# Router set-up moved into tile 0, loads reordered, w12 units dealt anew, biases placed earlier

### What is the reference?

```python
x = x + xattn(layernorm(x), ctx, mask, W, diagonal)      # relu(x W), relu(ctx W), softmax over 77, times ctx
h = layernorm(x)
y1 = _ln(h + _mha(h, ...), ln1_g, ln1_b)                 # attention between the 2 rows l = 0, 1
gates = softmax(y1 @ wg); idx = argmax(gates)            # top-1, loc = place among the tokens of that expert
disp[idx * cap + loc] = y1                               # dropped where loc >= cap
h_e = disp @ w1 + b1 ; y_e = h_e @ w2 + b2               # no function between the two products
y2 = _ln(y1 + gate * y_e[slot], ln2_g, ln2_b)
x = x + y2
```

### What was edited?

The ring's pairs, x and the weights are loaded in another order, with other waits between them; x of tiles 2 and 3 has its own transfer. The biases that were stored repeated over 128 columns are stored as single columns and broadcast by the matmul's operand, and the diagonal joins the same transfer. The router set-up uses another PSUM bank and stands in tile 0's steps. Tile 0 has no w12 units, the others 12 each (10 or 9 before) up to tile 7. VectorE's expert loop has another order. Two bias matmuls stand ahead of the last router_places, and the last b12_sums behind the first transposes of expert rows.

```diff
--- before.py
+++ after.py
@@ -24,16 +24,16 @@
 NEG = -10000.0
 
 C_ID, C_TOK, C_REV, C_SGN, C_PLACE, C_END = 0, 128, 144, 160, 176, 208
-K_G1, K_BQ, K_WG, K_BV, K_BO, K_BE1, K_END = 0, 2, 10, 26, 282, 538, 794
+K_G1, K_BQ, K_WG, K_BV, K_BO, K_BE1, K_DIAG, K_END = 0, 2, 10, 26, 28, 30, 32, 34
 R_BO, R_G1, R_BE1, R_G2, R_BE2 = range(5)
 
 
-UNITS = [(8, 8, 0)] + [(2, 6, 2)] * 5 + [(2, 5, 2)] * 2 + [(2, 10, 4), (8, 4, 16)]
+UNITS = [(0, 0, 0), (4, 6, 2), (4, 6, 2), (4, 4, 4), (4, 6, 2), (4, 6, 2), (4, 6, 2), (4, 4, 4), (4, 8, 4), (8, 4, 16)]
...
@@ -167,7 +166,7 @@
             return 16 * (e // 2 + 1)
 
         def ld(j):
-            return min(j, 2)
+            return (0, 1, 2, 2, 3, 3, 3, 3)[j]
 
         def bc(t):
             return t.unsqueeze(1).broadcast_to([P, L, D])
@@ -180,21 +179,26 @@
             sp.dma_start(x_ft[:, 0], x_fm[:, 0]).then_inc(s_xf[0], 16)
             sp.dma_start(x_sb[:, 0], x_tok[:, 0]).then_inc(s_xt[0], 16)
             sp.wait_ge(s_xf[0], 16)
+            sp.dma_start(wn_sb, wnat).then_inc(s_wn, 16)
+            sp.dma_start(win_sb[:, :, 0:3 * D], win).then_inc(s_win, 16)
             sp.dma_start(x_ft[:, 1], x_fm[:, 1]).then_inc(s_xf[1], 16)
             sp.dma_start(x_sb[:, 1], x_tok[:, 1]).then_inc(s_xt[1], 16)
-            sp.dma_start(ring[:, 0].rearrange("p w t d -> p (w t d)"), w12in[0]).then_inc(s_w[0], 16)
-            sp.dma_start(k_sb, cols).then_inc(s_k, 16)
-            sp.dma_start(win_sb[:, :, 0:3 * D], win).then_inc(s_win, 16)
-            sp.dma_start(wn_sb, wnat).then_inc(s_wn, 16)
             sp.dma_start(wo_sb[:, :, 0:D], wo).then_inc(s_wo, 16)
             sp.dma_start(rows[:, :, :].rearrange("p r d -> p (r d)"), rows_in.partition_broadcast(P)).then_inc(s_rows, 16)
+            sp.dma_start(x_ft[:, 2:4], x_fm[:, 2:4]).then_inc(s_xf[2], 16)
+            sp.dma_start(x_sb[:, 2:4], x_tok[:, 2:4]).then_inc(s_xt[2], 16)
+            sp.wait_ge(s_win, 16)
+            sp.dma_start(ring[:, 0].rearrange("p w t d -> p (w t d)"), w12in[0]).then_inc(s_w[0], 16)
             sp.dma_start(b1c[:, :, :].rearrange("p t e -> p (t e)"), b1t).then_inc(s_b1, 16)
-            sp.dma_start(ring[:, 1].rearrange("p w t d -> p (w t d)"), w12in[1]).then_inc(s_w[1], 16)
-            sp.dma_start(x_ft[:, 2:NJ], x_fm[:, 2:NJ]).then_inc(s_xf[2], 16)
-            sp.dma_start(x_sb[:, 2:NJ], x_tok[:, 2:NJ]).then_inc(s_xt[2], 16)
             sp.wait_ge(s_zb, 1)
             sp.dma_start(b12p[0:32, :, :].rearrange("p e d -> p (e d)"), b2.partition_broadcast(32)).then_inc(s_b2, 16)
+            sp.wait_ge(s_rows, 16)
+            sp.dma_start(ring[:, 1].rearrange("p w t d -> p (w t d)"), w12in[1]).then_inc(s_w[1], 16)
+            sp.wait_ge(s_w[0], 16)
+            sp.dma_start(x_ft[:, 4:NJ], x_fm[:, 4:NJ]).then_inc(s_xf[3], 16)
+            sp.dma_start(x_sb[:, 4:NJ], x_tok[:, 4:NJ]).then_inc(s_xt[3], 16)
             sp.wait_ge(s_zero, 1)
+            sp.wait_ge(s_w[1], 16)
             for e in range(E):
                 sp.dma_start(xdisp[e * CAP:(e + 1) * CAP].rearrange("(p r) d -> p (r d)", p=P), zero).then_inc(s_zd, 16)
 
@@ -366,7 +370,7 @@
         @block.scalar
         def _(act):
             act.dma_start(ctxT[:, :, :], ctx_fm).then_inc(s_ctx, 16)
-            act.dma_start(diag_sb[:, :], diagc).then_inc(s_diag, 16)
+            act.dma_start(k_sb, cols).then_inc(s_k, 16)
             act.dma_start(cst[:, :], cst_in).then_inc(s_cst, 16)
             act.dma_start(ctx_sb[:, :, :], ctx_nat).then_inc(s_ctxn, 16)
 
@@ -470,6 +474,8 @@
                     oT_copy(k - 1)
                 if k == NJ + 1:
                     base_norm(NJ - 1)
+                    act.wait_ge(s_eps, 2)
+                    act.activation(nmr[:, 0, :], mhalf[:, :], ACT.Sqrt, bias=epst[:, 0:1], scale=-1.0).then_inc(s_sd, 1)
                 w12_copies(k, 2)
 
             def xeT_copy(e):
@@ -480,8 +486,6 @@
                 act.wait_ge(s_var["z"], e + 1)
                 act.activation(sdz[:, e, :], mvz[:, e, :, 1], ACT.Sqrt, bias=epst[:, 0:1]).then_inc(s_sd, 1)
 
-            act.wait_ge(s_eps, 2)
-            act.activation(nmr[:, 0, :], mhalf[:, :], ACT.Sqrt, bias=epst[:, 0:1], scale=-1.0).then_inc(s_sd, 1)
             for e in range(3):
                 xeT_copy(e)
             for e in range(E):
@@ -628,36 +632,37 @@
 
             def b12_add(e):
                 dve.wait_ge(s_bp, e + 1)
-                dve.tensor_tensor(b12p[:, e, :], PP[:, 1, 0:D] if e < E - 3 else TB[:, 0:D], b12p[:, e, :], ALU.add).then_inc(s_b12, 1)
-
-            stats_x(0)
+                dve.tensor_tensor(b12p[:, e, :], TB[:, 0:D] if E - 3 <= e < E - 1 else PP[:, 1, 0:D], b12p[:, e, :], ALU.add).then_inc(s_b12, 1)
+
             dve.wait_ge(s_wm, 1)
             dve.tensor_tensor(wc[:, :, :], wx_sb[:, :, :], QB[:, 0:D].unsqueeze(1).broadcast_to([P, 2, D]), ALU.subtract).then_inc(s_wc, 1)
-            dve.wait_ge(s_diag, 16)
+            dve.wait_ge(s_k, 16)
             dve.wait_ge(s_x2p, 1)
             for c in range(2):
-                last = dve.tensor_scalar(x2n[:, c, :], KV[:, c * L * S2:(c + 1) * L * S2], 0.0, diag_sb[:, c:c + 1], ALU.max, ALU.mult)
+                last = dve.tensor_scalar(x2n[:, c, :], KV[:, c * L * S2:(c + 1) * L * S2], 0.0, k_sb[:, K_DIAG + c:K_DIAG + c + 1], ALU.max, ALU.mult)
             last.then_inc(s_x2n, 1)
+            stats_x(0)
             dve.wait_ge(s_mask, 16)
             dve.tensor_scalar(nmask[:, :, :].rearrange("p l s -> p (l s)"), mask_i[:, :], 1.0, -NEG, ALU.subtract, ALU.mult).then_inc(s_nm, 1)
             dve.wait_ge(s_nm, 1)
 
-            def setup_early():
-                dve.wait_ge(s_k, 16)
-                for c in range(2):
-                    last = dve.tensor_scalar(g1wg[:, c, :], k_sb[:, K_WG + c * E:K_WG + (c + 1) * E], k_sb[:, K_G1 + c:K_G1 + c + 1], None, ALU.mult)
-                last.then_inc(s_gw, 1)
-                dve.wait_ge(s_cst, 16)
-                dve.tensor_copy(placec[:, :], cst[:, C_PLACE:C_PLACE + 32]).then_inc(s_pc, 1)
-
-            def setup_late():
+            dve.wait_ge(s_k, 16)
+            for c in range(2):
+                last = dve.tensor_scalar(g1wg[:, c, :], k_sb[:, K_WG + c * E:K_WG + (c + 1) * E], k_sb[:, K_G1 + c:K_G1 + c + 1], None, ALU.mult)
+            last.then_inc(s_gw, 1)
+            dve.wait_ge(s_cst, 16)
+            dve.tensor_copy(placec[:, :], cst[:, C_PLACE:C_PLACE + 32]).then_inc(s_pc, 1)
+
+            def setup_gate():
                 dve.wait_ge(s_gw, 1)
                 dve.wait_ge(s_gm, 1)
-                dve.tensor_tensor(win_sb[:, :, 3 * D:3 * D + E], VB[:, 0:E].unsqueeze(1).broadcast_to([P, 2, E]), g1wg[:, :, :], ALU.subtract).then_inc(s_G, 1)
-                dve.tensor_copy(win_sb[:, :, 3 * D + E:WIN], VB[:, 16:24].rearrange("p (c h) -> p c h", c=2)).then_inc(s_kM, 1)
-                dve.tensor_scalar(nbwg[:, :], VB[:, 32:40], -1.0, None, ALU.mult).then_inc(s_bw, 1)
+                dve.tensor_tensor(win_sb[:, :, 3 * D:3 * D + E], PP[:, 1, 0:E].unsqueeze(1).broadcast_to([P, 2, E]), g1wg[:, :, :], ALU.subtract).then_inc(s_G, 1)
+                dve.tensor_copy(win_sb[:, :, 3 * D + E:WIN], PP[:, 1, 16:24].rearrange("p (c h) -> p c h", c=2)).then_inc(s_kM, 1)
+                dve.tensor_scalar(nbwg[:, :], PP[:, 1, 32:40], -1.0, None, ALU.mult).then_inc(s_bw, 1)
+
+            def setup_out_gate():
                 dve.wait_ge(s_wgp, 1)
-                dve.tensor_copy(wo_sb[:, :, D:GC], VB[:, 48:64].rearrange("p (c e) -> p c e", c=2)).then_inc(s_woG, 1)
+                dve.tensor_copy(wo_sb[:, :, D:GC], PP[:, 1, 48:64].rearrange("p (c e) -> p c e", c=2)).then_inc(s_woG, 1)
 
             def setup_bo2():
                 dve.wait_ge(s_b2p, 1)
@@ -673,8 +678,6 @@
                     diff(k - 1)
                 if k < NJ:
                     shift_max(k)
-                if k == 0:
-                    setup_early()
                 if k >= 2:
                     stats_y(k - 2)
                     gained_y(k - 2)
@@ -684,10 +687,12 @@
                     nlogits(k - 2)
                     choose(k - 2)
                     normed_y(k - 2)
+                if k == 0:
+                    setup_gate()
                 if k < NJ:
                     residual(k)
                 if k == 0:
-                    setup_late()
+                    setup_out_gate()
                 if 1 <= k <= NJ:
                     scored(k - 1)
                 if 1 <= k <= NJ:
@@ -759,18 +764,17 @@
             for e in range(E + 2):
                 if e < E:
                     expert_sum(e)
+                if e >= 2:
+                    gained(e - 2)
                 if 1 <= e <= E:
                     inverse_deviation(e - 1)
+                if e >= 2:
+                    expert_out(e - 2)
+                if 1 <= e <= E:
+                    minus_mean_rstd(e - 1)
                 if e < E:
                     sum_stats(e)
-                if 1 <= e <= E:
-                    minus_mean_rstd(e - 1)
```

(79 more changed lines are left out.)

### Where does the old version spend its time?

One profiled execution on the slowest core, in us unless ns is written; L12 is line 12 of the kernel. 1 busy time (PEld: TensorE's weight loads), 2 busy tenths in 40 slices (PEclk: granted clock), 3 DMA queues, 4 the chain that ended last, 5 costly groups with the idle time before them and its releaser, 6 DMA issues.

```text
span 235.5 us, 3327 instructions
## 1 busy us (share of the span) xinstructions
PE 200.1 (85%) x1042; PEld 155.8 (66%) x1042; DVE 152.2 (65%) x501; ACT 66.5 (28%) x179; POOL 116.1 (49%) x183
## 2 busy tenths in 40 slices
PE   2759989999989899899899899788998898999300
PEld 2648978678758688678679578546776675777200
DVE  0433024547986998997997997976856501699950
ACT  2110203213224325324234225113222134355520
POOL 2514001342327768828837848826745470036673
PEclk9976967999999999999999999979999999999955
DMA  6999999636027120237237110119148179602211
GB/s 189 367 391 421 400 378 396 226 74 289 0 42 316 49 89 1 89 100 303 89 86 319 77 57 1 72 41 356 65 125 329 41 204 343 261 22 72 80 47 46
DMA packets 11737, 40.36 MB, mean 171 GB/s; under 512 B 1869, under 2 KB 4961, under 8 KB 10408
## 3 DMA queue, kind: packets, MB, share of 16 engines
q1 hardware_dynamic: 9104, 34.68, 39.9%
q0 software_dynamic: 2096, 5.05, 6.0%
q10 hardware_dynamic: 520, 0.42, 0.6%
HBM read 28.88 MB, written 12.62 MB: 176 GB/s over the span
## 4 chain that ended last, share of the span: by engine, by line
PE 63%; DVE 19%; POOL 5%; issue 5%; DMA 2%; ACT 2%; POOLq 1%; SPq 0%; DVEq 0%
PE psW L877 16%; PE psTB L783 7%; PE psQ L827 6%; PE psKV L847 5%; PE psP L854 5%; PE psTB L802 3%; PE psTB L790 3%; PE psTA L808 3%; PE psV L835 3%; DVE xres L525 3%; PE psP L891 2%; DMA x_sb<-in_x_tok 2%; DVE disp L721 2%; DVE disp L750 2%; DVE disp L755 2%
## 5 line engine op out<-in xcount | busy, mean ns | idle before, releaser
L877 PE MATMUL psW<-ring 128*128 128x256 f32 x256 | 63.5, 393 | 3.3 <-ACT w L374 3.3
L877 PEld LDWEIGHTS psW<-ring 128*128 128x128 f32 x256 | 49.3, 197 | 11.6 <-issue 5.0
L362 POOL DMA_INDIRECT out_x<-disp,arena x16 | 16.1, 1009 | 22.1 <-DVE disp L755 15.7
L298 POOL DMA_INDIRECT slot_rows<-disp,slot x16 | 16.3, 1017 | 11.8 <-DVE slot L627 6.8
L783 PE MATMUL psTB<-arena,wc 128*128 128x256 f32 x64 | 15.7, 388 | 4.7 <-DVE xres L525 4.1
L255 POOL TENSOR_TENSOR disp<-xres,rows 128x512 f32<-128x512 f32 x8 | 10.2, 1272 | 15.0 <-DVE o_sb L564 13.7
L827 PE MATMUL psQ<-win_sb,hT 128*128 128x256 f32 x64 | 16.6, 405 | 0.7 <-ACT hT L374 0.7
L261 POOL TENSOR_TENSOR hb<-h_sb,bo 128x512 f32<-128x512 f32 x8 | 10.1, 1266 | 12.5 <-DVE bo L666 11.5
L783 PEld LDWEIGHTS psTB<-arena,wc 128*128 128x128 f32 x64 | 11.6, 189 | 7.0 <-issue 4.8
L854 PE MATMUL psP<-wo_sb,oT 128*128 128x264 f32 x64 | 16.1, 394 | 0.0
L847 PE MATMUL psKV<-win_sb,hd 128*128 128x512 f32 x32 | 15.1, 595 | 0.0
(11 more groups left out here) (167 smaller groups left out, 418.0 us busy)
## 6 DMA issues: line engine op xcount, KB each, us to landing
ring<-in_w12in SPq DMA_DIRECT2D x8, 2048.0 KB, 7.5
slot_rows<-disp SPq DMA_DIRECT2D x8, 514.0 KB, 24.0
arena<-slot_rows SPq DMA_DIRECT2D x7, 514.0 KB, 6.0
out_x<-x_sb SPq DMA_DIRECT2D x8, 256.0 KB, 2.2
arena<-in_x_fm SPq DMA_DIRECT2D x1, 1536.0 KB, 18.3
x_sb<-in_x_tok SPq DMA_DIRECT2D x1, 1536.0 KB, 23.2
win_sb<-in_win SPq DMA_DIRECT2D x1, 768.0 KB, 11.9
rows<-in_rows SPq DMA_DIRECT2D x1, 640.0 KB, 12.9
```

The lines of the kernel that those rows point to most:

```text
L298: pool.indirect_dma_start(out=xdisp, out_offset=bass.IndirectOffsetOnAxis(ap=slot[:, l, j:j + 1], axis=0), in_=disp[:, l * NJ + j, :], in_ ...
L362: pool.indirect_dma_start(out=out_rows, out_offset=bass.IndirectOffsetOnAxis(ap=slots_i[:, e, s, TOK:TOK + 1], axis=0), in_=zo[:, c:c + D] ...
L877: mm = pe.matmul(AC[:, c * D:(c + 1) * D], ring[:, e % 2, 0, t, c * P:(c + 1) * P], ring[:, e % 2, 1, t, :], start=(t == 0), stop=(t == 7))
```

### How fast was the old version?

| what | value |
|---|---|
| time, median of 3 | 239.5 us (238.0 to 239.53) |
| profiled execution: time, span | 237.24 us, 235.5 us |
| TensorE matmul busy | 200.1 us, 85% |
| VectorE busy | 152.2 us, 65% |
| GpSimd busy | 116.1 us, 49% |
| ScalarE busy | 66.5 us, 28% |
| chain that ended last | PE 63%, DVE 19%, POOL 5%, issue 5% |
| L877, the w12 units | 63.5 us busy, 256 instructions (two per unit) |
| bytes moved | 40.36 MB, mean 171 GB/s |

### Did it help?

Run time went down by 6.7%.

The changed kernel took 219.48 us (median of 10; 218.67 to 221.28), the kernel before 237.97 us in the same series (median of 10; 234.05 to 239.53). The ratio is 0.9328, 95% interval 0.9268 to 0.9387: faster by 6.7%. The ratio leaves out executions over 1.5% above the fastest of their kernel in the series, for the kernel before those above 237.5 us, so it gives less than the medians do (18.5 us), and ratios of different series are not set against each other. The profiled execution has a span of 217.8 us against 235.5; it took 237.24 us in the kernel before, so it is not one of the shortest there.

A forecast was written before the change was run, and what follows sets the result against it. TensorE was taken to bound the kernel almost throughout. The terms -11.0 (start), -0.2 (middle) and -2.3 (end) summed to -13.5 us, thus 226.0 us, range 221.0 to 232.0.

The forecast's parts named there:

- Start: Tile 0: 16 w12 units leave, the router set-up moves into its softmax gaps; 12.3 us of pieces, counted as -11.0 us.
- Middle: Tiles 1 to 7: 16 units add 7.1 us, 5.3 hidden at xres waits, w-copy waits fall about 2; about -0.2 us.
- End: Last unit to first expert product: earlier biases, sums beside copy save some 2.8 us; VectorE's tail costs 0.5; -2.3 us.
- The strongest way to the other side: Tile 0 waits for weights under reordered loads, later pairs miss gaps, 7.1 us unhidden; about 243 us, slower 0.02.

### Why was the prediction mostly right, and where it fell short?

The forecast was 226.0 us (221.0 to 232.0) from 239.5, that is -13.5 us. The measured medians are 237.97 and 219.48 us, and the profiled spans differ by 17.7 us. The ratio of 0.9328 makes 223.4 us of the 239.5, inside the range; the median of 219.48 itself lies below it. The direction was right, and so was the view that TensorE bounds the kernel almost throughout. By the two traces the sum is 4.2 us short: 2.5 us in tile 1, 1.3 us in the middle and 0.4 us at the end. In the first two the lower clock of TensorE had cost more than the forecast gave it.

The main cause of the gain is TensorE's start: it reaches the scores of tile 2 at 40.6 us instead of 54.1, 13.5 of the 17.7 us. Two parts make it, the removal of the 16 units (the matmul calls that form w12) from tile 0 and the move of the router set-up into tile 0's gaps, and they work together. With the old table of units put back alone (16 units in tile 0) the span was 226.0 us, with the router set-up put back alone 226.4, against 217.8; with the new table alone in the old kernel it was 230.8 against 235.5.

*Start, forecast -11.0 us.* The forecast added the units' 8.7 us and the set-up's 3.5 us, and took off 1.3 us for a wait for weights and for the lower clock. The first transposes of h came 11.0 us earlier, as forecast. There was no wait for weights, but the product behind the set-up (x1 of the next tile) ran at half clock, 3.61 us instead of 1.73. So the total is right; that the two parts are worth 8.7 and 3.5 us each by itself is not. With the units alone taken away from the old kernel the first transposes came only 2.3 us earlier (3.2 if a first load that landed 0.9 us later is set aside), against 6.1 us with the set-up in its new place. TensorE then had little to do in tile 0, was granted 0.50 of its clock from 18 to 34 us, and did the x1 product and the set-up at about half speed, which cost 4.4 us; a wait for VectorE's xres (the sum that the next product needs) cost 1.1 us more.

With the set-up alone put back behind tile 0 the loss was 8.6 us and not 3.5. The granted clock fell in the changed kernel as well, but stayed down only from about 16 to 22.5 us, and with the set-up put back from 17 to 34 us. Filling tile 0's idle places with eight matmul calls whose results nothing uses won 4.1 us of span back, with a clock of 1.00 from 12 to 18 us and 0.88 from 18 to 24. So about half of what the set-up's move is worth came through the clock. The Trainium skill, "TensorE: Matmul & The Clock Gate", Part 1, has it that "the default state is throttled, and activity releases the throttle"; by that rule the filled kernel should run its start faster although it does more, and there the runs agree (223.65 against 228.5 us). They agree less where the set-up was put back: TensorE was busy for all 6 us from 18 to 24 us and for 9.16 of the next 10, and the clock stayed at 0.50.

*Start, left out.* The forecast's start ended with the set-up. The kernel before had a second stretch at half clock behind the set-up's waits of 0.6 and 0.3 us (0.50 from about 31.5 to 38 us), so that tile 1's transposes, scores and query took 0.95, 1.62 and 2.47 us; after, 0.49, 0.85 and 1.89. These 1.8 us are most of 2.5 us more that were gained by the scores of tile 2. The sums of the first expert's bias, 1.0 us, also moved out of this tile, and two more units, 0.9 us, came in; most of the rest is 0.3 us of waiting for xres.

*The loads.* That the set-up might wait for its weights was seen as a risk. It does not, because of the new order: with the old order TensorE waited 6.3 us for them and the kernel took 228.6 us.

*Middle, forecast -0.2 us, measured -1.5 us* from the scores of tile 2 to the last router places. That two more units ahead of each tile's wait for xres are hidden was right: the wait from 60 to 160 us fell from 3.8 to 0.2 us, and came back to 3.8 with the old table. Mis-sized were the units' waits for ScalarE's copy of the matrix before (w), from which the forecast took about 2 us. All 3.3 us went, and the longest, 2.54 us, had been followed by 3.67 us at a clock of 0.54, for work that takes 1.9 us elsewhere. The biases, 1.7 us, are also done inside this stretch now, in the former wait ahead of the last places.

*End, forecast -2.3 us, measured -2.7 us.* From the last places to the first expert product it took 11.58 us instead of 14.26, since the biases now stand in a former wait and the last sums run beside ScalarE's copy. With the old order of TensorE's end put back it took 14.25 us and the kernel 221.6 us. The forecast's 0.5 us for the new order of VectorE's expert loop was not there: from the first expert product to the end of the span are 38.1 us before and after, and also 38.1 us in the two kernels between that differ in that order (the old one with the new table alone, the new one with the set-up put back). In the trace after, the chain runs through GpSimd's output scatters from 191.3 us on, 16 of about 1 us with pauses of 0.3 to 0.7 us between them, so VectorE's order may have some room there. No kernel changed that order alone, so this part is not shown.

*The strongest way to the other side* was that tile 0 waits for its weights and later pairs come late. Neither occurred.

### What carries over to other kernels?

Work that stands in the chain only because of where it was written is worth moving into an engine's dependency gaps, and on TensorE perhaps twice: it leaves the chain, and it fills idle places. Here the granted clock was at half for some 7 us of the start with the set-up in the gaps and for some 17 us with it behind them. Such a move is not the sum of its parts: before adding up "removed" stretches, look at the granted clock of the stretch that remains, and ask what TensorE will do in it. Where equal pieces are dealt to gaps, end a group with a gap when the next one needs its copy, and put a piece or two more ahead of each recurring wait.

### What did the runs show of the hardware that was not expected?

- Short idle places were enough to be followed by a lower clock. In the kernel with the set-up put back TensorE was busy for 2.54 of 6 us from 12 to 18 us, with no wait over 1.9 us, and was granted 0.50 from 18 to 34 us. One stop of 2.54 us in the kernel before was followed by 0.54 for 3.67 us.
- A busy TensorE did not prevent the fall. In the changed kernel, with 5.49 of the 6 us from 12 to 18 us busy, the clock still fell at about 16 us; with the eight added calls, at 5.62 of 6 us, it fell only at about 22.5 us. Why then, the runs do not settle.
- Having fallen, the clock stayed down under a busy TensorE: with the set-up put back 9.16 of the 10 us from 24 to 34 us were busy, at 0.50 throughout. What released it there, and not earlier, the runs do not settle. In the changed kernel it was back at 1.00 by 24 us.
- The kernel before spread over 234.05 to 239.53 us between runs, the changed kernel over 218.67 to 221.28. In a second series of the kernel before, the three executions of 234.29 to 234.74 us had a mean granted clock of 0.950 or 0.951 and three of 237.87 to 239.47 us had 0.937; one of 240.42 us had 0.951. In a third series all seven, 237.42 to 239.62 us, had 0.933 to 0.937. The profiled execution of the kernel before had 0.936. So about 3 us of the 17.7 us may be lower clock that the shortest executions do not have; no trace of one of them is kept. What decides it was not looked into.
